# Attention products with the values stationary in four column quadrants, sixteen matmuls per block of eight positions

**Profile.** The page is one execution under the profiler, slowest core; times in us unless marked ns, Lnnn a source line. Parts: engine busy times, 40 slices in busy tenths (PEclk is TensorE's granted clock), DMA queues, the critical chain, the costliest instruction groups (busy, mean ns, idle before and its releaser), DMA issues. The chain is left out here.

```text
span 2790.8 us, 44918 instructions
## 1 busy us (share of the span) xinstructions
PE 2602.5 (93%) x14713; PEld 2341.2 (84%) x14713; DVE 1343.5 (48%) x3138; ACT 1134.9 (41%) x2023; POOL 982.3 (35%) x648
## 2 busy tenths in 40 slices
PE   5999999999999999999999997679999999999997
PEld 5898888898898898898898897568888888888886
DVE  3233443344344344334334323534457777777774
ACT  3344444444444444444444433223333344443432
POOL 2012132032023122122122213510037777777775
PEclk7566866766767767767767757789999999999999
DMA  4113224124223223223223211422245555555553
GB/s 127 41 51 106 63 75 122 48 76 118 52 76 107 62 76 106 63 76 104 65 75 99 67 48 54 158 93 90 97 159 149 137 140 141 150 151 151 146 138 56
DMA packets 143347, 272.86 MB, mean 98 GB/s; under 512 B 15680, under 2 KB 94656, under 8 KB 138176
## 3 DMA queue, kind: packets, MB, share of 16 engines
q1 hardware_dynamic: 113024, 228.84, 26.9%
q0 software_dynamic: 30144, 41.77, 7.4%
HBM read 143.85 MB, written 76.36 MB: 79 GB/s over the span
## 5 line engine op out<-in xcount | busy, mean ns | idle before, releaser
L707 DVE CUSTOM_DVE_ANT_0 pf<-bank,bias_q 128x512 f32<-128x512 f32 x512 | 353.5, 691 | 1015.9 <-PE bank L403 1006.6
L435 PEld LDWEIGHTS bank<-v,pt 128*128 128x128 f32 x4096 | 733.2, 266 | 5.6
L435 PE MATMUL bank<-v,pt 128*128 128x33 f32 x4096 | 713.5, 330 | 0.0
L523 ACT ACTIVATE pt<-bank 128x512 f32<-128x512 f32 x512 | 305.3, 596 | 665.5 <-PE bank L413 661.4
L992 POOL TENSOR_TENSOR wl<-raw,wh 128x1024 fp32r<-128x1024 f32 x120 | 309.3, 2770 | 361.3 <-DVE wh L1257 361.3
L413 PE MATMUL bank<-ident,pf 128*128 128x128 f32 x2048 | 430.4, 350 | 0.3 <-ACT pf L530 0.3
L1283 DVE TENSOR_TENSOR al<-am,ah 128x512 fp32r<-128x512 f32 x220 | 335.2, 1524 | 153.6 <-ACT ah L1225 150.9
L413 PEld LDWEIGHTS bank<-ident,pf 128*128 128x128 f32 x2048 | 345.6, 180 | 66.4 <-issue 47.9
L790 POOL DMA_INDIRECT xg_dram<-xn,idx x120 | 123.1, 1026 | 772.1 <-DVE idx L690 741.2
L530 ACT ACTIVATE pf<-pf,nmax 128x512 f32<-128x512 f32 x512 | 365.2, 714 | 45.5 <-DVE nmax L707 45.4
L1135 PE MATMUL fbank<-xh,wh 128*128 128x512 f32 x880 | 349.2, 397 | 14.0 <-DVE xl L1272 11.4
(11 more groups left out here) (174 smaller groups left out, 3421.1 us busy)
## 6 DMA issues: line engine op xcount, KB each, us to landing
raw<-in_w_all SPq DMA_DIRECT2D x39, 1536.0 KB, 8.6
stack<-qk SPq DMA_DIRECT2D x384, 128.0 KB, 2.5
xb<-xg_dram SPq DMA_DIRECT2D x39, 520.0 KB
adj_i<-in_adj SPq DMA_DIRECT2D x32, 512.0 KB
xn<-in_x SPq DMA_DIRECT2D x16, 512.0 KB, 5.3
xn_dram<-xn SPq DMA_DIRECT2D x16, 512.0 KB
xp<-in_x SPq DMA_DIRECT2D x16, 512.0 KB, 6.1
xnp<-xn_dram SPq DMA_DIRECT2D x16, 512.0 KB, 7.4
```

The source lines that it names most:

```text
L435: last = pe.matmul(C[eh % 2][:, VW * et:VW * et + DK + 1], pt[ep % RING][:, kt, :], vs[:, kt, eh, 0:DK + 1], start=kt == 0, stop=kt == NT - 1)
L523: act.activation(pt[ep % RING][:, :, :], T[ep % 2][:, :].rearrange("p (k q) -> p k q", q=P), ACT.Copy).then_inc(t_free, 1)
L707: dve.tensor_tensor_reduce(pf[r][:, :], S[p % 2][:, :], bias_q[1 - par][:, t, :], -SCALE, -3.0 * MASKED, ALU.add, ALU.min, nmax[:, r:r + 1 ...
```

**Old kernel.**

| | before |
|---|---|
| median of 3 runs | 2784.29 us |
| profiled execution | 2792.57 us |
| its span | 2790.8 us |
| TensorE matmul busy | 2602.5 us (93%) |
| VectorE busy | 1343.5 us (48%) |
| ScalarE busy | 1134.9 us (41%) |
| GpSimd busy | 982.3 us (35%) |
| mean granted TensorE clock | 0.808 |

**Computes.**

```python
x = x + gnn(_layernorm(x), adj, ...)
# gnn:
q = (x @ Wq.T).reshape(b, n, NH, DK)          # b 16, n 512, NH 8, DK 32
k = (x @ Wk.T).reshape(b, n, NH, DK)
v = (x @ Wv.T).reshape(b, n, NH, DK)
scores = jnp.einsum('bqhd,bkhd->bhqk', q, k) / jnp.sqrt(jnp.float32(DK))
scores = jnp.where(mask, scores, -jnp.inf)
attn = jax.nn.softmax(scores, axis=-1)
c = jnp.einsum('bhqk,bkhd->bqhd', attn, v).reshape(b, n, h)
gate = jax.nn.sigmoid(jnp.concatenate([c, x], axis=2) @ Wg.T + bg)
return gate * x + (1.0 - gate) * c
```

**Patch.** The roles in the product are swapped. The head's values (128x32) are stationary and 256 probability columns (two query tiles) move; each of four heads writes its own 32 partitions of one bank. The product of four heads by two query tiles, 16 matmuls over the four key tiles, is issued at one position for eight positions. The order of positions in a batch changes to suit: groups of four heads, pairs of query tiles. The result is transposed, so ScalarE copies it to `ct` and TensorE transposes it back, four 128x128 pieces per group of four heads, twice a batch. The column of ones goes: ScalarE's exponential writes the row sum (`accum_out`) to `den`. Normalising happens twice per batch instead of eight times, `c_tok` has one buffer instead of two, `pt` two large ones instead of four small ones, and the units and the other fixed steps move to other positions.

```diff
-UNIT_AT = {"R0": 1, "C0": 6, "C1": 7, "Z0": 10, "Z1": 11, "Z2": 12, "Z3": 13, "P0": 14, "P1": 15, "Q0": 18,
-           "K0": 19, "Q1": 20, "K1": 21, "V0": 22, "V1": 23, "X0": 24, "X1": 25, "L0": 28}
+UNIT_AT = {"R0": 4, "C0": 9, "C1": 10, "Z0": 13, "Z1": 14, "Z2": 15, "Z3": 16, "P0": 17, "P1": 18, "Q0": 20,
+           "K0": 21, "Q1": 22, "K1": 23, "V0": 24, "V1": 25, "X0": 27, "X1": 28, "L0": 30}
...
-    PV = 4
-    NORM = 2 * NT
+    PV = 10
+    BACK = 22
     RING = 4
+    GRP = 4
+    TB_ = 2 * GRP
+    HALF = 2 * P
...
-        pt = [sb(f"pt{i}", [P, NT, P]) for i in range(RING)]
+        pt = [sb(f"pt{i}", [P, GRP, NT, HALF]) for i in range(2)]
+        ct = [sb(f"ct{i}", [P, N]) for i in range(2)]
...
+        def tile_of(p):
+
+            return p // 16, p // 8 % 2, p % GRP, 2 * (p // 8 % 2) + p % 8 // GRP
...
@@ tensor @@
-                            pe.wait_ge(t_free, eb * POS + ep + 1)
+                            pe.wait_ge(t_free, eb * POS + ep + TB_)
                             for kt in range(NT):
-                                last = pe.matmul(C[eh % 2][:, VW * et:VW * et + DK + 1], pt[ep % RING][:, kt, :],
-                                                 vs[:, kt, eh, 0:DK + 1], start=kt == 0, stop=kt == NT - 1)
+                                for j in range(GRP):
+                                    last = pe.matmul(C[g][DK * j:DK * j + DK, HALF * r:HALF * r + HALF],
+                                                     vs[:, kt, GRP * g + j, :], pt[r][:, j, kt, :],
+                                                     start=kt == 0, stop=kt == NT - 1)
                             last.then_inc(pv, 1)
+                        eb, ep, was = behind(b, p, BACK + 1, att)
+                        if was and ep % 16 == 0:
+
+                            g = ep // 16
+                            pe.wait_ge(s_ct, eb * 2 + g + 1)
+                            for i in range(NT):
+                                last = pe.transpose(C[g][:, P * i:P * i + P], ct[g][:, P * i:P * i + P], ident[:, :])
+                            last.then_inc(b_full, 1)
@@ scalar @@
-                            act.activation(pf[r][:, :], pf[r][:, :], ACT.Exp, bias=nmax[:, r:r + 1],
-                                           scale=-1.0).then_inc(p_exp, 1)
+                            act.activation(pf[i][:, :], pf[i][:, :], ACT.Exp, bias=nmax[:, i:i + 1], scale=-1.0,
+                                           accum_out=den[:, g, tq, j:j + 1]).then_inc(p_exp, 1)
+                        eb, ep, was = behind(b, p, BACK, att)
+                        if was and ep % 16 == 0:
+
+                            g = ep // 16
+                            act.wait_ge(pv, eb * 4 + 2 * g + 2)
...
+                            act.activation(ct[g][:, :], C[g][:, :], ACT.Copy).then_inc(s_ct, 1)
@@ vector @@
-            def normalise(b, h, s):
+            def normalise(b, g):
...
+                dve.reciprocal(rden[:, g, :, :], den[:, g, :, :]).then_inc(s_den, 1)
+                dve.wait_ge(s_den, b * 2 + g + 1)
+                dve.tensor_tensor(c_tok[:, :, P * g:P * g + P].rearrange("p i (j d) -> p i j d", d=DK),
+                                  C[g][:, :].rearrange("p (i j d) -> p i j d", j=GRP, d=DK),
+                                  rden[:, g, :, :].rearrange("p i (j o) -> p i j o", o=1)
+                                  .to_broadcast([P, NT, GRP, DK]), ALU.mult).then_inc(s_norm, 1)
```

More of the change, by code:

```diff
@@ L19 @@
 XW = 256 + 4
-UNIT_AT = {"R0": 1, "C0": 6, "C1": 7, "Z0": 10, "Z1": 11, "Z2": 12, "Z3": 13, "P0": 14, "P1": 15, "Q0": 18,
-           "K0": 19, "Q1": 20, "K1": 21, "V0": 22, "V1": 23, "X0": 24, "X1": 25, "L0": 28}
[L26 to L30, removed]
+UNIT_AT = {"R0": 4, "C0": 9, "C1": 10, "Z0": 13, "Z1": 14, "Z2": 15, "Z3": 16, "P0": 17, "P1": 18, "Q0": 20,
+           "K0": 21, "Q1": 22, "K1": 23, "V0": 24, "V1": 25, "X0": 27, "X1": 28, "L0": 30}
+ACT_AT = {"exp": 3}
+DVE_AT = {"choose": 1, "mark": 2, "weigh": 4, "place": 6, "stat": 9, "var": 10, "bias0": 12, "gate": 18, "x1": 19,
+          "stat2": 20, "var2": 21, "bias1": 26}
+POOL_AT = {"rstd": 11, "xn": 12, "diff": 9, "x1": 14, "rstd2": 22, "xn2": 23}
+SCATTER_AT = {7: 0, 8: 1, 15: 2, 16: 3, 17: 4, 18: 5, 19: 6, 20: 7}
 def attention_phase(nc, sems, x, adj, wqkv, wgate, bg, router_w, xn_dram, x1_dram, xt2_dram, xg_dram,
@@ L51, in attention_phase @@
     EVAC = 2
-    PV = 4
-    NORM = 2 * NT
+    PV = 10
+    BACK = 22
     RING = 4
+    GRP = 4
+    TB_ = 2 * GRP
+    HALF = 2 * P
     POS = NH * NT
-    VW = DK + 2
     ctx = ExitStack()
@@ L82, in attention_phase @@
         SR = 3 * DK
-        v = [sb(f"v{s}", [P, NT, NH, VW]) for s in range(2)]
+        v = [sb(f"v{s}", [P, NT, NH, DK]) for s in range(2)]
         pf = [sb(f"pf{i}", [P, N]) for i in range(RING)]
-        pt = [sb(f"pt{i}", [P, NT, P]) for i in range(RING)]
+        pt = [sb(f"pt{i}", [P, GRP, NT, HALF]) for i in range(2)]
+        ct = [sb(f"ct{i}", [P, N]) for i in range(2)]
         nmax = sb("nmax", [P, RING])
-        rden = sb("rden", [P, NH, NT])
-        c_tok = [sb(f"c_tok{s}", [P, NT, D]) for s in range(2)]
+        den = sb("den", [P, 2, NT, GRP])
+        rden = sb("rden", [P, 2, NT, GRP])
+        c_tok = sb("c_tok", [P, NT, D])
         ct_h = sb("ct_h", [P, KF, N], F32R)
@@ L157, in attention_phase @@
         s_den = sem("s_den")
+        s_ct = sem("s_ct")
+        b_full = sem("b_full")
         s_d = sem("s_d")
@@ L279, in body @@
                 for h in range(NH):
-                    if h == 2 and pre:
+                    if h == 4 and pre:
                         sp.wait_ge(s_xn, B * NT + NT)
@@ L284, in body @@
                                      xn[:, :, :]).then_inc(s_xnst, 16)
-                    if h == 3 and pre:
+                    if h == 4 and pre:
                         sp.wait_ge(s_bias, B * 2 + 1)
@@ L293, in body @@
                         if att:
-                            sp.wait_ge(s_full, b * POS + r * NT + NT)
+                            sp.wait_ge(s_full, b * POS + 16 * (r // GRP) + 12 + r % GRP + 1)
                             sp.nop().then_inc(s_held_sp, 1)
@@ L343, in do_unit @@
                     if isinstance(b, int) and b == -1:
-                        pe.wait_ge(s_set, 15)
+                        pe.wait_ge(s_set, 7)
                     pe.wait_ge(g_free, unit(b, "P1") + 1)
@@ L357, in do_unit @@
                 elif name[0] == "C":
-                    pe.wait_ge(s_norm, A * NH + NH)
-                    last = turn(o, c_tok[s], k)
+                    pe.wait_ge(s_norm, A * 2 + 2)
+                    last = turn(o, c_tok, k)
                 elif name[0] == "Z":
@@ L398, in body @@
                             n = b * POS + p
-                            if t == 0:
-                                pe.wait_ge(s_ref[h], b * 48 + 48)
+                            g, r, j, tq = tile_of(p)
+                            hd = GRP * g + j
+                            if tq == 0:
+                                pe.wait_ge(s_ref[hd], b * 48 + 48)
                             if not isinstance(b, int) or b > 0 or p >= 2:
                                 pe.wait_ge(s_done, n - 1)
-                            pe.matmul(S[p % 2][:, :], stack[0:SR, h, 0, P * t:P * t + P], stack[0:SR, h, 1, :],
+                            pe.matmul(S[p % 2][:, :], stack[0:SR, hd, 0, P * tq:P * tq + P], stack[0:SR, hd, 1, :],
                                       start=True, stop=True).then_inc(s_full, 1)
@@ L424, in body @@
                         eb, ep, was = behind(b, p, PV, att)
-                        if was:
-                            eh, et = ep // NT, ep % NT
+                        if was and ep % TB_ == 0:
+                            g, r = ep // 16, ep // TB_ % 2
                             vs = v[here if ep <= p else par]
@@ L430, in body @@
                                 pe.wait_ge(g_free, unit(eb - 1, "V1") + 1)
-                            if et == 0 and not (isinstance(eb, int) and eb == 0 and eh < 2):
-                                pe.wait_ge(s_norm, eb * NH + eh - 1)
-                            pe.wait_ge(t_free, eb * POS + ep + 1)
+                            if r == 0 and (not isinstance(eb, int) or eb > 0):
+                                pe.wait_ge(s_norm, eb * 2 + g - 1)
+                            pe.wait_ge(t_free, eb * POS + ep + TB_)
                             for kt in range(NT):
-                                last = pe.matmul(C[eh % 2][:, VW * et:VW * et + DK + 1], pt[ep % RING][:, kt, :],
-                                                 vs[:, kt, eh, 0:DK + 1], start=kt == 0, stop=kt == NT - 1)
+                                for j in range(GRP):
+                                    last = pe.matmul(C[g][DK * j:DK * j + DK, HALF * r:HALF * r + HALF],
+                                                     vs[:, kt, GRP * g + j, :], pt[r][:, j, kt, :],
```

(70 more changed lines are left out.)

**Forecast.** The prediction took TensorE to bound the attention stage, busy 1400 of 1500 us between 300 and 1800 us. Its terms summed as 2784 - 262 + 20 + 60 - 60 = about 2540 us, range 2350 to 2800.

**After the run.** The edit saved 19.9% of the run time.

The kernel takes 2230.29 us, median of 4 runs (2226.33 to 2232.42), against 2786.85 us before, median of 4: ratio 0.801, 95% interval 0.797 to 0.805. The profiled execution took 2226.33 us, its span is 2224.5 us and its mean granted clock 0.954 (0.808 before). The change made the kernel 557 us faster; the forecast was 2540 us, range 2350 to 2800.

A forecast was written before the change was run, and what follows sets the result against it.

The forecast's parts named there:

- product: Attention stage: 17 slots, 5.4 us per block instead of 9.5 us, saving 4.1 us per block, 262 us in all.
- other matmuls, mostly through the clock: Attention stage: dense columns in the blocks lift TensorE's clock for part of the slow stretches, saving 60 us.
- transposes back: Attention stage: transposing the result back adds 128 transposes on TensorE, about 20 us.
- TensorE idle: Attention stage: ScalarE idles while a block is issued and bare positions at 2.4 GHz gain nothing; 60 us given back.
- TensorE bounds the stage, and the weight load paces the old product: Attention stage: TensorE busy 1400 of 1500 us; 128-column weight loads pace the 33-column products, 9.5 us for eight positions.
- The price of a pass: New product: a pass of 256 moving columns estimated from transposes at 0.42 us, 0.21 at 2.4 GHz, mean 0.32.
- How far the quadrants overlap: New product: a product's two passes follow each other while neighbours overlap, so 17 slots, 5.4 us per block.
- The clock: Attention stage: blocks stream columns without a gap and may lift the clock in part of the slow stretches, 60 us.
- The give-back of 60 us for waits on the other engines: Attention stage: ScalarE needs 1.31 us per position plus reading the row sum, so 60 us of the saving is lost.
- The strongest case for slower, quadrants one after another at 2930 us: Attention blocks take 10.1 us with ScalarE and VectorE idle, about 2 us more per block plus transposes; slower 0.14.

**Why the forecast of 2540 us was wrong, and what made the kernel faster.**

The direction was right, the size less than half of what came: 244 us less forecast, 557 us measured. The main cause of the gain is that the attention product all but left TensorE: its recorded busy time fell from 713.5 us to 130.9 us. With the schedule of the changed kernel and the old operand roles put back, the kernel took 2766.59 us (one run); with the new roles 2230.29 us. The new order, the fused row sum and the fewer normalisations are together worth less than 1% beside the old product. They are worth little beside a small one too: with three quarters of the product left out, the new schedule took 2187.93 us and the old schedule, with the old roles and on another chip, 2206.82 us.

The terms of the forecast beside the measured ones, in us for 16 batches. The measured ones are per-batch times from twelve batches of each trace, with each matmul counted up to the start of the next, times 16; the first and last batches account for most of the difference to 557 us. A block is the product for eight positions.

| | forecast | measured |
|---|---|---|
| product | -262 | -489 |
| other matmuls, mostly through the clock | -60 | -183 |
| transposes back | +20 | +13 |
| TensorE idle | +60 | +120 |
| sum | -242 | -539 |

- **TensorE bounds the stage, and the weight load paces the old product: borne out.** The forecast put the old product at 9.5 us for eight positions; it took 9.6 us on average. A pass of it moves 33 columns and took 0.196 us at 1.2 GHz (1.57 us for eight). A transpose, with weights of the same 128 columns, moves 128 columns and took 0.21 us: nearly four times the moving columns changed the time by 8%. The new weights are 32 columns wide. In the traces the loads of the old product are recorded at 266 ns each, on average over both clock levels, and those of the new at 111 ns, nearly all at the higher level. The Trainium skill, TensorE: Matmul & The Clock Gate, section Part 2, says that the time of a weight load scales with its column count; the trace agrees in direction.
- **The price of a pass: the step that failed first.** I took 0.21 us at 2.4 GHz for a pass of 256 moving columns, scaled from the transposes with their 128 moving columns. Since their time hardly depends on the moving columns, it cannot be scaled by them. With the four heads one after another, so that neighbours share a quadrant, a pass took 0.141 us (4.52 us for 32). A better yardstick stood in the trace of before: the gate matmuls move 256 columns (of a type that needs one pass instead of two) and start 0.118 us apart at 2.4 GHz; the two lines here are ten starts apart:

```profile
1030.46 0.28 PE L323 MATMUL bank<-wg_l,xt_h 128*128 128x256 f32 x1
...
1031.64 0.28 PE L324 MATMUL bank<-wg_h,ct_l 128*128 128x256 f32 x1
```

- **How far the quadrants overlap: mis-sized too.** I forecast a pass pair in sequence with its neighbours overlapping, 17 slots, which is about half of 32. Measured is a factor of 2.4: 1.86 us for a block whose neighbouring matmuls go to different quadrants, against 4.52 us. Both errors together, and a clock that I took to stay low half of the time, made the forecast block 5.4 us where it took 2.0 us on average, and the saving 262 us where it was 489. The Trainium skill, same page, section Part 3, gives 2.38 times for three column tiles of 32 with 512 moving columns; four tiles with 256 columns of fp32 gave 2.4 times here.
- **The clock: I allowed 60 us for it, and for the wrong reason.** I expected the blocks' dense columns to lift it. It rose from 0.73 to 0.94 between 300 and 1150 us, but spreading the 16 matmuls over four positions left it at 0.93, and leaving out three quarters of the old product, with nothing added, gave 0.90 and 2206.82 us. What had held the clock at 1.2 GHz was mostly the old product. In the new schedule with the old roles, the clock fell from 2.4 to 1.2 GHz inside each of the 54 blocks of such products that began at 2.4 GHz, while it fell inside none of 47 blocks of the new product with the heads one after another. The Trainium skill, same page, section Part 1, says the gate follows how busy the engine has been. Here the recorded busy share does not show that: it was 95% at a clock of 0.73 before, 95% at 0.80 with the scores issued three times, 84% at 0.90 with a quarter of the old product and 82% at 0.94 after the change. The two parts of the gain are tied: the old product at 2.4 GHz throughout would take 512 x 0.81 = 415 us, so about 200 of its 616 us (38.5 us in each of 16 batches) were the price of running it partly at 1.2 GHz. That split is an estimate from slots; no run held the clock fixed.
- **The give-back of 60 us for waits on the other engines: right in kind, too small.** TensorE's idle time grew from 5.3 to 12.8 us per batch, 120 us over 16 batches. The wait for VectorE's low part of the input before the projections grew from 0.8 to 2.9 us per batch, waits for ScalarE's exponentials came in with 1.8 us and the wait for its copy ahead of the transposes back with 1.0 us. More idle time is also part of why taking out three quarters of the new product gave only 42 us; the other part is that the clock fell from 0.94 to 0.89.
- **The strongest case for slower, quadrants one after another at 2930 us: wrong.** The forecast's worst case was a block of 10.1 us. The run nearest to it, with the loop over heads outside, took 2403.09 us. A block of 4.52 us beats eight old slots at 6.5 us (2.4 GHz) or 12.6 us (1.2 GHz), and the clock stayed at 0.93.

What stays open: why three score matmuls per position moved the clock only from 0.73 to 0.80 while removing three of a position's four products moved it to 0.90. The runs show that the product's presence matters more than streaming added beside it, not which property of it the gate reacts to: the old product differs from the new one in its moving columns, in the width of its weights and in its tiling at once.

**What to carry to other kernels.**

When a matmul moves few columns past a full-width weight load, swap the operands if the other one is narrow, even at the price of a transpose back; put neighbours in different column quadrants, which here took another 173 us off. Price a pass from a row with the same number of moving columns, never from one that its weight load paces. Where TensorE is full at a clock below 1.0, ask which work the clock falls in: here, removing that work also gave 10.6 us per batch on the other matmuls, which had not been changed.

**What the runs showed of the hardware that I had not expected.**

- Four column quadrants overlap for fp32 products of two passes: 32 passes of 256 columns in 1.86 us at 2.4 GHz, against 4.52 us when neighbours share a quadrant.
- A TensorE recorded as 100% busy with products of 32 moving columns past 128-column weights dropped from 2.4 to 1.2 GHz inside the block, in 54 of 54 blocks that began at 2.4 GHz. In blocks of 256 moving columns past 32-column weights it did so in none of 50, nor in any of 47 where the block was longer (4.52 us).
- `accum_out` on the exponential cost a separate reading instruction on ScalarE, recorded at 0.19 us per position; the next instruction starts 0.09 us after it:

```profile
814.53 0.71 ACT L557 ACTIVATE pf<-pf,nmax 128x512 f32<-128x512 f32 x1
...
815.15 0.19 ACT L557 ACTIVATION_READ_ACCUMULATOR pf<-pf,nmax 128x1 f32 x1
815.24 0.59 ACT L546 ACTIVATE pt<-bank 128x512 f32<-128x512 f32 x1
```
